# Two heads accumulated in each row group of the softmax attentions' output

## The edit

V is read as one run of 512 columns. For the second head of a pair (b = 1) the 32-column window starts 16 columns sooner: it has 16 zeros of the head before, then the head's own values, its one and 7 zeros. Both heads are now accumulated in the same rows and the same 256 columns of O: the first in rows 0 to 8 of the group, the second in rows 16 to 24. The copy to OT moves 256 columns instead of 512, OT is transposed in four blocks instead of eight, into the first 256 columns of each bank of A in runs of 32, and the heads then stand in order, 16 columns each. The division is one VectorE product instead of two. The number and the width of the weighted matmuls stay.

```diff
--- before.py
+++ after.py
@@ -1236,16 +1236,16 @@
                 pe.wait_ge(e["qm"].sem, e["qm"].at(s + 1))
             else:
                 pe.wait_ge(e["ot"].sem, e["ot"].at(s, 1))
+            V = [c.V[:, s % 3, t].rearrange("p h i -> p (h i)") for t in range(T)]
             for b in range(2):
-                r = 2 * pr + b
+                starts = [ROWS * (4 * g + 2 * pr + b) - ROWS // 2 * b for g in range(G)]
                 for g in range(G):
-                    pe.matmul(c.O[g * ROWS:(g + 1) * ROWS, 0, b * L:(b + 1) * L],
-                              c.V[:, s % 3, 0, 4 * g + r, :], c.probs[:, 3 * pr + g // 2, b, 2 * (g % 2):2 * (g % 2) + 2, :],
-                              start=True, stop=False, skip_group_check=True)
+                    pe.matmul(c.O[g * ROWS:(g + 1) * ROWS, 0, 0:L], V[0][:, starts[g]:starts[g] + ROWS],
+                              c.probs[:, 3 * pr + g // 2, b, 2 * (g % 2):2 * (g % 2) + 2, :],
+                              start=b == 0, stop=False, skip_group_check=True)
                 for g in range(G):
-                    mm = pe.matmul(c.O[g * ROWS:(g + 1) * ROWS, 0, b * L + P:(b + 1) * L],
-                                   c.V[:, s % 3, 1, 4 * g + r, :], c.probs[:, 3 * pr + 2, b, g, :],
-                                   start=False, stop=True, skip_group_check=True)
+                    mm = pe.matmul(c.O[g * ROWS:(g + 1) * ROWS, 0, P:L], V[1][:, starts[g]:starts[g] + ROWS],
+                                   c.probs[:, 3 * pr + 2, b, g, :], start=False, stop=b == 1, skip_group_check=True)
             mm.then_inc(e["pv"].sem, 1)
 
         def out_transposes(s):
@@ -1257,8 +1257,8 @@
             else:
                 pe.wait_ge(e["ctx"].sem, e["ctx"].at(s - 1))
             for t in range(T):
-                for r in range(G):
-                    mm = pe.transpose(c.A[:, t, r * P:(r + 1) * P], c.OT[:, r, t * P:(t + 1) * P], c.ident[:])
+                for pr in range(2):
+                    mm = pe.transpose(c.A[:, t, 0:L].rearrange("p (g a i) -> p g a i", g=G, a=2)[:, :, pr, :], c.OT[:, pr, t * P:(t + 1) * P], c.ident[:])
             mm.then_inc(e["ctx_ps"].sem, 1)
 
         def ctx_transposes(s):
@@ -1387,7 +1387,7 @@
             act.wait_ge(e["pv"].sem, e["pv"].at(s, pr + 1))
             if s > 0:
                 act.wait_ge(e["ctx_ps"].sem, e["ctx_ps"].at(s - 1))
-            act.copy(c.OT[:, 2 * pr:2 * pr + 2].rearrange("p r l -> p (r l)"), c.O[:, 0]).then_inc(e["ot"].sem, 1)
+            act.copy(c.OT[:, pr], c.O[:, 0, 0:L]).then_inc(e["ot"].sem, 1)
 
         def ctx_copy(s):
             act.wait_ge(e["ctxt_ps"].sem, e["ctxt_ps"].at(s))
@@ -1523,14 +1523,12 @@
             if s > 0:
                 dve.wait_ge(e["ctx"].sem, e["ctx"].at(s - 1))
                 dve.wait_ge(e["ctxt_ps"].sem, e["ctxt_ps"].at(s - 1))
-            dve.reciprocal(c.rinv[:], c.A[:].rearrange("p t (r g i) -> p t r g i", r=G, g=G)[:, :, :, :, HD])\
-                .then_inc(e["rinv"].sem, 1)
+            heads = c.A[:, :, 0:L].rearrange("p t (n i) -> p t n i", i=ROWS // 2)
+            rinv = c.rinv[:].rearrange("p t a b -> p t (a b)")
+            dve.reciprocal(rinv, heads[:, :, :, HD]).then_inc(e["rinv"].sem, 1)
             dve.wait_ge(e["rinv"].sem, e["rinv"].at(s))
-            for t in range(T):
-                sums = c.A[:, t].rearrange("p (r g i) -> p r g i", r=G, g=G)[:, :, :, 0:HD]
-                out = c.ctx_sb[:, t, :].rearrange("p (g r d) -> p r g d", g=G, r=G)
-                dve.tensor_tensor(out, sums, c.rinv[:, t].unsqueeze(3).broadcast_to((P, G, G, HD)), ALU.mult)\
-                    .then_inc(e["ctx"].sem, 1)
+            dve.tensor_tensor(c.ctx_sb[:].rearrange("p t (n d) -> p t n d", d=HD), heads[:, :, :, 0:HD],
+                              rinv.unsqueeze(3).broadcast_to((P, T, NH, HD)), ALU.mult).then_inc(e["ctx"].sem, T)
 
         def residual(s):
             dve.wait_ge(e["out_ps"].sem, e["out_ps"].at(s))
```

## The program it belongs to

```python
q = (x @ wq_w + wq_b).reshape(b, l, NH, HD)     # NH = 16, HD = 8, l = 256
k = (x @ wk_w + wk_b).reshape(b, l, NH, HD)
v = (x @ wv_w + wv_b).reshape(b, l, NH, HD)
q, k = apply_rope(q, pos, ROPE_BASE), apply_rope(k, pos, ROPE_BASE)
scores = jnp.einsum('bnqh,bnkh->bnqk', q, k) / scale
scores = jnp.where(causal, scores, jnp.finfo(scores.dtype).min)
attn = jax.nn.softmax(scores, axis=-1)
ctx = jnp.einsum('bnqk,bnkh->bnqh', attn, v)
ctx = ctx.transpose(0, 2, 1, 3).reshape(b, l, D)
return ctx @ wo_w + wo_b
```

## The kernel as it stood

| | |
|---|---|
| median of 3 runs | 1569.21 us (1567.13 to 1578.73) |
| profiled execution, its own time | 1563.2 us |
| its span | 1561.5 us |
| mean granted TensorE clock | 0.906 |
| TensorE matmul / weight load busy | 1313.6 us (84%) / 1038.7 us (67%) |
| VectorE busy | 981.9 us (63%) |
| ScalarE busy | 757.8 us (49%) |
| GpSimd busy | 510.4 us (33%) |
| chain that ended last | PE 69%, DVE 11%, issue 8%, POOL 6%, ACT 4% |
| softmax stages in the trace, about | 70 to 340 us (rope), 560 to 860 us (latent) |

### Profiler output for the unedited kernel

One profiled execution on the slowest core, in us unless ns is written; L12 is line 12 of the kernel. 1 busy time (PEld: TensorE's weight loads), 2 busy tenths in 40 slices (PEclk: granted clock), 3 DMA queues, 4 the chain that ended last, 5 costly groups with the idle time before them and its releaser, 6 DMA issues.

```text
span 1561.5 us, 33335 instructions
## 1 busy us (share of the span) xinstructions
PE 1313.6 (84%) x12160; PEld 1038.7 (67%) x12160; DVE 981.9 (63%) x2656; ACT 757.8 (49%) x1352; POOL 510.4 (33%) x849
## 2 busy tenths in 40 slices
PE   4899999882397479999998657999969999998887
PEld 3666666661397357777775435666649999996676
DVE  4677777745375567788874583444445666665756
ACT  1466655532243236556664334677654555543332
POOL 0144444434544744554555230111111011002433
PEclk8899999975699579999997786999989999998989
DMA  8200000000223100000000000000000000000001
GB/s 292 61 1 2 2 1 2 1 2 27 61 76 113 36 9 2 2 2 2 2 1 2 1 1 1 2 1 2 2 1 1 1 1 2 1 2 1 1 21 34
DMA packets 32689, 30.31 MB, mean 19 GB/s; under 512 B 4672, under 2 KB 29328, under 8 KB 31888
## 3 DMA queue, kind: packets, MB, share of 16 engines
q1 hardware_dynamic: 30480, 23.98, 5.0%
q0 software_dynamic: 2048, 4.20, 0.9%
HBM read 17.95 MB, written 10.22 MB: 18 GB/s over the span
## 4 chain that ended last, share of the span: by engine, by line
PE 69%; DVE 11%; issue 8%; POOL 6%; ACT 4%; DMA 1%; SPq 0%; POOLq 0%; DVEq 0%; ACTq 0%
PE O L2222 8%; PE S L1178 7%; PE O L1242 4%; PE A L1132 4%; PE O L2700 3%; PE S L370 3%; PE S L2204 2%; PE O L440 2%; PE A L1154 2%; PE S L2206 2%; PE S L2205 2%; PE A L1155 2%; PE S L1168 2%; PE O L1246 2%; POOL rstd L177 2%
## 5 line engine op out<-in xcount | busy, mean ns | idle before, releaser
L1383 ACT ACTIVATE probs<-S 128x1024 f32<-128x1024 f32 x192 | 196.8, 1025 | 158.1 <-PE S L1178 158.0
L1037 POOL TENSOR_SCALAR_AFFINE_SELECT probs<-probs 128x512 f32<-128x512 f32 (+1 forms) x192 | 151.1, 787 | 370.1 <-ACT probs L1383 370.1
L173 POOL TENSOR_TENSOR ve<-mv,eps 128x2 f32<-128x2 f32 x112 | 22.0, 197 | 544.2 <-DVE mv L165 544.2
L1493 DVE TENSOR_REDUCE nm<-S 128x4 f32<-128x1024 f32 x128 | 156.2, 1221 | 64.0 <-PE S L1178 62.6
L2290 ACT ACTIVATE probs<-S,eb 128x256 f32<-128x256 f32 x256 | 107.6, 473 | 117.9 <-PE S L2206 117.9
L2222 PE MATMUL O<-ew,probs 128*128 128x128 f32 x1024 | 137.8, 278 | 0.3 <-ACT probs L2290 0.2
L2222 PEld LDWEIGHTS O<-ew,probs 128*128 128x128 f32 x1024 | 125.1, 192 | 5.2 <-ACT probs L2290 3.5
L1178 PEld LDWEIGHTS S<-KS,QS 32*128 32x128 f32 x1024 | 73.8, 190 | 57.3 <-issue 57.3
L1178 PE MATMUL S<-KS,QS 32*128 32x256 f32 (+1 forms) x1024 | 110.1, 314 | 0.0
L2437 DVE SCALAR_TENSOR_TENSOR probs<-O,sc,probs 128x128 f32<-128x128 f32 x224 | 68.4, 346 | 63.3 <-PE O L2222 58.9
L1178 PE MATMUL S<-QM,KS 32*128 32x256 f32 (+1 forms) x1024 | 105.2, 305 | 2.2 <-DVE QM L1516 1.4
(11 more groups left out here) (391 smaller groups left out, 3318.8 us busy)
## 6 DMA issues: line engine op xcount, KB each, us to landing
ew<-in_w SPq DMA_DIRECT2D x2, 2048.0 KB
moe_rows<-zeros SPq DMA_DIRECT2D x1, 2944.0 KB, 13.4
probs<-moe_rows SPq DMA_DIRECT2D x23, 128.0 KB, 2.4
ew<-in_w SPq DMA_DIRECT2D x2, 1024.0 KB
out<-X SPq DMA_DIRECT2D x16, 128.0 KB, 1.8
moe_made<-ctx_sb SPq DMA_DIRECT2D x12, 128.0 KB, 1.8
moe_made<-ctxT SPq DMA_DIRECT2D x11, 128.0 KB, 1.8
probs<-in_spread SPq DMA_DIRECT2D x1, 1024.0 KB, 5.0
```

Of the source, the lines that this page charges most:

```text
L1037: pool.affine_select(block, block, [[0, heads], [1, P]], ALU.is_ge, 0.0, base=0, channel_multiplier=-1)\
L1383: act.activation(c.probs[:, n].rearrange("p b g l -> p b (g l)"), c.S[:, 1], ACT.Exp, scale=self.scale)\
L1493: dve.tensor_reduce(c.nm[:, 1, 2 * pr:2 * pr + 2, 2 * u:2 * u + 2], c.S[:, 0].rearrange("p b (g k) -> p b g k", g=2), AX.X, ALU.max, negat ...
```

## On the chip

Run time went up by 3.6%.

| | before | after |
|---|---|---|
| median | 1570.76 us (1567.13 to 1578.73, 4 runs) | 1628.04 us (1621.95 to 1633.97, 4 runs) |
| ratio | | 1.0359, 95% interval 1.0314 to 1.0404: slower |
| profiled execution, its own time / its span | 1563.2 / 1561.5 us | 1626.24 / 1624.5 us |
| mean granted TensorE clock | 0.906 | 0.860 |
| TensorE matmuls, busy and number | 1313.6 us, 12160 | 1369.2 us, 12032 |

A forecast was written before the change was run, and what follows sets the result against it. It took the softmax stages to be bound by TensorE's fixed order of work and a few waits per sequence; 1.6 us from the product and perhaps 0.6 us at each drain, about 3 us in all, gave 1566.5 us, between 1560 and 1573 us.

The forecast's parts named there:

- the transposes run in the shadow of a wait for a row maximum: TensorE, softmax stages: four of eight transposes go, about 0.45 us per sequence, only lengthening the row-maximum wait that follows.
- the strongest way to slower: Softmax stages: TensorE idles more, its granted clock falls to 0.93, costing about 20 us, so 1586 us; slower by over 1%: 0.07.
- The 0.93: Granted TensorE clock supposed for the softmax stages in the slower case, 5% of some 400 us of matmul-paced path.
- The output copy: ScalarE, ahead of an exponential that waited 0.48 us for the scores: ending 0.2 us sooner moves nothing.
- The single product: VectorE division, rope layer, on the path through the context: one product instead of two saves about 0.1 us, 16 x 0.1 = 1.6 us.
- the drains of the two stages: Ends of the two layers, where nothing hides transposes and copies: perhaps 0.6 us saved at each.
- The forecast saving of 0.2%: Whole kernel: the sum of the savings, about 3 us.
- The weighted matmuls: TensorE: they stay 32 with the same columns, only adding into one half bank instead of writing two.

## Afterwards

### Why the prediction was wrong

The main cause: the four transposes that the change removes for each sequence had filled TensorE's time between two of its waits. Without them TensorE's granted clock falls to half, 1.2 GHz, for part of most sequences, and the matmuls behind, which are on the path, run at half speed. The granted clock of the two softmax stages went from 0.95 and 0.94 to 0.84 and 0.85, and the stages (the attention with rope and the one with latent keys and values) from 298.2 and 290.0 to 328.0 and 316.2 us: 56 of the 63 us by which the profiled span grew. With all of the change kept and only the four transposes done a second time at their place, the clock was 0.95 and 0.97 and the time 1.0025 of the kernel before (0.9988 to 1.0062).

Step by step:

- The prediction held that the transposes run in the shadow of a wait for a row maximum, so that taking half of them away only makes this wait longer. That was right as far as waits go: in the rope stage the weight load behind the transposes waited 0.68 us instead of 0.25 us (0.45 us by the matmuls). In the latent stage, of which the prediction read no such wait, the one that grew is for the copy of the transposed input, from 0.65 to 1.09 us. The step that failed is that the longer wait was then taken as free. In a kernel with the four extra transposes in the next wait instead, this wait stayed 0.45 us and the rope stage took 291.4 us at a clock of 0.97; with the change alone it took 328.0 us at 0.84. The wait itself costs next to nothing, the lower clock that follows does.
- The prediction named the granted clock as the strongest way to slower: down by 0.05 to 0.93, about 20 us, with a chance of 0.07 for slower by over 1%. The mechanism was the right one, its size and its chance were far off. The clock fell by 0.11 and 0.09 and the price was 56 us in the stages, 57 us in the median. The 0.93 was a guess beside two stages (0.98 where TensorE was 92% busy, 0.73 where it was 58% busy). But a mean over a stage did not decide: with the same number of matmuls per stage as before, and the added four at a place where TensorE has no wait, the kernel took 1630.35 us, at 0.87 and 0.88 in the two stages.
- The output copy was taken to be off the path, ahead of an exponential that waits for the scores anyway. Right: with the copy at 512 columns again and two products for the division, but four transposes, the kernel took 1626.27 us, as the full change did.
- The single product was to save 0.1 us per sequence in the rope stage, and the drains of the two stages some more, 3 us in all. In the chain that ended last the product takes 0.44 us against 0.50 us, so even less than was said, 1 us in 16 sequences. With the clock restored by the doubled transposes, what is left of the change measured 1.0025 of the kernel before (0.9988 to 1.0062): anything from a gain of 0.1% to a loss of 0.6%. The forecast saving of 0.2% did not show, nor could one of 0.1% be told from zero.
- The weighted matmuls were to cost the same. Right: the wide ones have a mean of 424 ns after and 419 before over the whole execution, with the lower clock in it.

The half-rate stretches are seen in one matmul. These two lines are one matmul of the stack, the run of matmuls that spreads the rotated queries and keys over A, in the kernel before and in the kernel after (count, duration in ns min/median/max, first and last start):

```profile
L1154 PE MATMUL A<-hi,spread x256: 275/281/582, 23.0 to 820.0; 128*128 128x256 f32 x128
```

```profile
L1154 PE MATMUL A<-hi,spread x256: 276/415/581, 23.1 to 883.0; 128*128 128x256 f32 x128
```

The minimum and the maximum stayed; the median went from the 0.28 us of the full clock to the 0.41 us that this matmul shows at half of it. In the rope stage it stands right behind the context wait (1.13 us), where the clock falls.

By the Trainium skill, "TensorE: Matmul & The Clock Gate", the section "What's actually happening", the throttled state is the default and activity releases it. The trace agrees: in the rope stage the fall comes behind two waits (0.45 and 1.13 us), and shortening either of them with four transposes brought the clock of the stage back (0.95 and 0.97). The same page, in "Part 4: PE-mode transpose", states that transposes do not count as TensorE being busy for this gate in the same way. Here the measurement decides otherwise: four more transposes at the old place took the clock of the rope stage from 0.84 to 0.95 and 54 us off the time. Whether these fp32 transposes run in the mode that the page speaks of no run shows.

What stays open: why the clock falls in some sequences and not in all, and why the stage between the two, which the change doesn't touch, lost 4.7 us (218.3 to 223.0, clock 0.74 to 0.71), and the stretch ahead of the rope stage 4.3 us (50.8 to 55.1); no run was made for these.

### What to carry to other kernels

Work that hides in a wait of another engine is free to keep, and may not be free to remove: before taking it out of TensorE, add up what TensorE still does from one wait to the next there, and look at the granted clock of the matmuls that follow on the path. If a change that removes TensorE work makes the kernel slower, compare the granted clock by stage first; putting idle work back at the same place tests it in one run. Here such work paid only in or just ahead of a wait: the same four transposes at a place without a wait brought no time back (1630.35 us), though the clock of the two stages rose by 0.03.

### What the runs showed of the hardware that was not expected

The clock reacts to small changes. 0.45 us of TensorE work per sequence of about 18 us, gone from ahead of two waits (0.25 us, which became 0.68 us, and 1.13 us), was enough to take the granted clock of a 300 us stage from 0.95 to 0.84, though no wait there became longer than 1.13 us and TensorE was busy for 8.0 of the 10 us ahead of the fall. And the place counts: with the same four transposes put into the context wait the rope stage took 291.4 us, less than the 298.2 us of the kernel before, while the latent stage, whose wait stands ahead of them, took 309.2 us at 0.91, against 290.0 us at 0.94 before.
